# Attention's queues in another order: group shares turned ahead of their half's scores, exponentials by halves, high parts of w1 moved

## What was changed

- TensorE: for each half, the shares are turned, two tiles of scores made, the products of the shares made, then the other two tiles of scores (semaphore `pe_sc`). The turned weights and attended values follow by halves. The `idle_work` in attention is gone; ahead of the first turned rows it is 13 matmuls instead of 6. `turn_rows` signals after its first and after its second four transposes.
- ScalarE: the first half's group exponential stands before the second half's gelu, the second's after it, so functions change more often. The pieces of w1 stand elsewhere: 12 to 15 all behind the second norm. `high_rows(0)` stands before `mixed_weights()`. A square root of one element (`warm`) stands before the last eviction of weights.
- VectorE: shares by halves, `weights(0)` ahead of the second half's mask, and one instruction per half spreads the weights where there were four.

The diff, cut to its core; definitions whose body is as before are left out:

```diff
...
             def high_rows(f, bank_a):
-                act.wait_ge(S["pe_hT"], f + 1)
+                act.wait_ge(S["pe_hT"], 2 * f + 1)
                 act.activation(tah[:, cols[f]], bank_a, ACT.Copy).then_inc(S["a_t"], 1)
+                act.wait_ge(S["pe_hT"], 2 * f + 2)
...
                 if f == 0:
+                    high_rows(0, b7)
                     mixed_weights()
-                    high_rows(0, b7)
                     high_w1(2)
...
-            for f in range(2):
+            def take_q(f):
...
-                if f == 0:
-                    high_rows(1, b4)
...
-                if f == 0:
-                    take_values(0)
-                    high_w1(4)
-                    high_w1(5)
-            act.wait_ge(S["s_alpha"], 16)
-            act.activation(sig[:, 1:2], sig[:, 0:1], ACT.Exp, scale=-1.0).then_inc(S["a_sig"], 1)
-            for f in range(2):
+            def group_exp(f):
...
-            high_w1(6)
-            high_w1(7)
-            for f in range(2):
...
-            take_values(1)
-            act.wait_ge(S["v_sig"], 1)
-            act.wait_ge(S["p_hb"], 2)
-            for f in range(2):
+            def share_values(f):
...
-            high_w1(8)
-            high_w1(9)
-            for f in range(2):
...
-                if f == 0:
-                    high_w1(10)
-                    high_w1(11)
-                    high_w1(12)
-                    high_w1(13)
+            take_q(0)
+            take_k(0)
+            high_rows(1, b4)
+            group_gelu(0)
+            take_values(0)
+            take_q(1)
+            act.wait_ge(S["s_alpha"], 16)
+            act.activation(sig[:, 1:2], sig[:, 0:1], ACT.Exp, scale=-1.0).then_inc(S["a_sig"], 1)
+            group_exp(0)
+            take_k(1)
+            group_gelu(1)
+            take_values(1)
+            take_groups(0)
+            group_exp(1)
+            act.wait_ge(S["v_sig"], 1)
+            act.wait_ge(S["p_hb"], 2)
+            share_values(0)
+            share_values(1)
+            high_w1(4)
+            take_groups(1)
+            high_w1(5)
+            score_exp(0)
+            high_w1(6)
+            high_w1(7)
+            take_weights(0)
+            high_w1(8)
+            high_w1(9)
+            score_exp(1)
+            act.activation(warm[:, :], cst[:, C_ONE:C_ONE + 1], ACT.Sqrt)
+            take_weights(1)
             for f in range(2):
                 deviation(f, f + 4)
                 act.wait_ge(S["v_nmr"], f + 3)
                 norm_rows(hb, f)
-                act.wait_ge(S["pe_h2T"], f + 1)
+                if f == 0:
+                    high_w1(10)
+                    high_w1(11)
+                act.wait_ge(S["pe_h2T"], 2 * f + 1)
                 act.activation(hnTa[:, cols[f]], (b7, b4)[f], ACT.Copy).then_inc(S["a_hT"], 1)
-            high_w1(14)
-            high_w1(15)
+            for c in range(12, 2 * E):
+                high_w1(c)
...
+            low_heads(0)
+            low_rows(1, b4)
+            groups_less_max(0)
+            group_shares(0)
+            low_heads(1)
...
+            groups_less_max(1)
+            group_shares(1)
...
-            def masked_scores(f):
+            def masked_groups(f):
                 dve.wait_ge(S["pe_gw"], f + 1)
...
                 dve.sem_inc(S["v_gwm"], 1)
+            def masked_scores(f):
+                dve.wait_ge(S["pe_sc"], f + 1)
                 link(dve.scalar_tensor_tensor(tt[:, half[f], :], (b7, b4)[f].rearrange("p (t n) -> p t n", n=P), SCALE,
                                               gwm[:, half[f], :], ALU.mult, ALU.mult))
...
-                for t in range(f * HALF, (f + 1) * HALF):
-                    ins = dve.tensor_tensor(Aw[:, t, :].rearrange("p (b n) -> p b n", n=PLACES),
-                                            ct[:, t, :].unsqueeze(1).broadcast_to([P, P // PLACES, PLACES]),
-                                            diag.rearrange("p (b n) -> p b n", n=PLACES), ALU.mult)
-                ins.then_inc(S["v_A"], 1)
+                spread = [P, HALF, P // PLACES, PLACES]
+                dve.tensor_tensor(Aw[:, half[f], :].rearrange("p t (b n) -> p t b n", n=PLACES),
+                                  c.unsqueeze(2).broadcast_to(spread),
+                                  diag.rearrange("p (b n) -> p b n", n=PLACES).unsqueeze(1).broadcast_to(spread),
+                                  ALU.mult).then_inc(S["v_A"], 1)
+            masked_groups(0)
             masked_scores(0)
             less_max(0)
+            weights(0)
+            masked_groups(1)
             masked_scores(1)
-            weights(0)
             less_max(1)
             weights(1)
...
-            idle_work(b7, 6)
-            turn_rows(0, 1, b6).then_inc(S["pe_hT"], 1)
...
+            idle_work(b7, 13)
+            turn_rows(0, 1, b6, "pe_hT")
...
-            for f in range(2):
+            def turn_groups(f):
+                pe.wait_ge(S["v_gw"], f + 1)
+                pe.wait_ge(S["a_q"], f + 3)
+                for t in range(HALF):
+                    mm = pe.transpose((b0, b1)[f][0:GROUPS, tok(t)], gw[:, f * HALF + t, :], ident)
+                mm.then_inc(S["pe_gwT"], 1)
+            def scores(f, tiles):
                 pe.wait_ge(S["a_q"], 2 * f + 2)
                 pe.wait_ge(S["v_qk"], f + 1)
-                for t in range(HALF):
+                for t in tiles:
                     T = f * HALF + t
                     dst = (b7, b4)[f][:, tok(t)]
                     pe.matmul(dst, q0[:, tok(T)], k0[:, tok(T)], start=True, stop=False)
-                    pe.matmul(dst, q1[:, tok(T)], k1[:, tok(T)], start=False, stop=True)
-            for f in range(2):
-                pe.wait_ge(S["v_gw"], f + 1)
-                if f == 0:
-                    pe.wait_ge(S["a_q"], 4)
-                for t in range(HALF):
-                    mm = pe.transpose((b0, b1)[f][0:GROUPS, tok(t)], gw[:, f * HALF + t, :], ident)
-                mm.then_inc(S["pe_gwT"], 1)
-            for f in range(2):
+                    mm = pe.matmul(dst, q1[:, tok(T)], k1[:, tok(T)], start=False, stop=True)
+                return mm
+            def group_products(f):
                 pe.wait_ge(S["a_gwT"], f + 1)
                 for t in range(HALF):
                     T = f * HALF + t
                     mm = pe.matmul((b6, b5)[f][:, tok(t)], gwT[:, tok(T)], gwT[:, tok(T)], start=True, stop=True)
                 mm.then_inc(S["pe_gw"], 1)
...
-            idle_work(b0, 3)
...
-            for f in range(2):
+            def turn_weights(f):
+                pe.wait_ge(S["v_A"], f + 1)
+                for t in range(HALF):
+                    mm = pe.transpose((b0, b1)[f][:, tok(t)], Aw[:, f * HALF + t, :], ident)
+                mm.then_inc(S["pe_AT"], 1)
+            def shared_values(f):
                 pe.wait_ge(S["v_gwm"], f + 1)
                 pe.wait_ge(S["a_vp"], 2)
                 pe.wait_ge(S["a_vps"], f + 1)
                 for T in range(f * HALF, (f + 1) * HALF):
                     pe.matmul(attended(T), gwm[:, T, :], vps[:, T, :], start=(T % 2 == 0), stop=False,
                               skip_group_check=True)
-            for f in range(2):
-                idle_work(b1, 6 - 4 * f)
-                pe.wait_ge(S["v_A"], f + 1)
-                for t in range(HALF):
-                    mm = pe.transpose((b0, b1)[f][:, tok(t)], Aw[:, f * HALF + t, :], ident)
-                mm.then_inc(S["pe_AT"], 1)
-                if f == 0:
-                    idle_work(b1, 2)
+            def scored_values(f):
                 pe.wait_ge(S["a_AT"], f + 1)
-                pe.wait_ge(S["a_vp"], 2)
-                for t in range(HALF):
-                    T = f * HALF + t
+                for T in range(f * HALF, (f + 1) * HALF):
                     mm = pe.matmul(attended(T), AT[:, T, :], vp[:, T, :], start=False, stop=True,
                                    skip_group_check=True)
                 mm.then_inc(S["pe_o"], 1)
+            for f in range(2):
+                turn_groups(f)
+                scores(f, range(2))
+                group_products(f)
+                scores(f, range(2, HALF)).then_inc(S["pe_sc"], 1)
+            turn_weights(0)
+            shared_values(0)
+            scored_values(0)
+            shared_values(1)
+            turn_weights(1)
+            scored_values(1)
...
```

More of the change, by code:

```diff
@@ L147, in tower @@
         sd = sb("sd", [P, TILES])
+        warm = sb("warm", [P, 1])
         nmr = sb("nmr", [P, TILES])
@@ L265, in tower @@
             p_cw pe_wtab v_wslot d_base p_tabr v_gid v_gwm a_vps a_g a_hi v_blk a_tabr a_top v_top a_hn
-            v_nmr v_hnb v_var a_sd v_off""".split()
+            v_nmr v_hnb v_var a_sd v_off pe_sc""".split()
         S = {n: sem(n) for n in names}
@@ L579, in take_values, with take_k, group_gelu @@
                                ACT.Copy).then_inc(S["a_vp"], 1)
-            for f in range(2):
+            def take_q(f):
```

(53 more changed lines are left out.)

## What the kernel has to compute

```python
def attn(x, W_qkv, b_qkv, W_proj, b_proj, W_gp, alpha):
    q, k, v = split(x @ W_qkv + b_qkv)
    scores = einsum('bnd,bmd->bnm', q, k) * d ** -0.5
    gw = softmax(gelu(v @ W_gp), axis=-1)              # group shares, 49 groups
    group_weight = einsum('bng,bmg->bnm', gw, gw)
    scores = softmax(scores * group_weight, axis=-1)
    a = sigmoid(alpha)
    return ((1 - a) * scores + a * group_weight) @ v @ W_proj + b_proj

h = tok(x)
h = h + attn(layernorm(h))
h = h + ffn(layernorm(h))    # gate, top 2 of 8 experts: gelu(x @ w1[e] + b1[e]) @ w2[e] + b2[e], and a recurrence
```

## The kernel as it stood

| | us |
|---|---|
| median of 3 runs (lowest to highest) | 239.63 (239.37 to 240.85) |
| the profiled execution: its own time | 239.7 |
| its span in the trace | 237.9 |
| TensorE (PE) busy | 203.9 (86%) |
| VectorE (DVE) busy | 139.0 (58%) |
| ScalarE (ACT) busy | 91.9 (39%) |
| GpSimd (POOL) busy | 80.6 (34%) |

### Its profile

The page is one execution under the profiler, slowest core; times in us unless marked ns, Lnnn a source line. Parts: engine busy times, 40 slices in busy tenths (PEclk is TensorE's granted clock), DMA queues, the critical chain, the costliest instruction groups (busy, mean ns, idle before and its releaser), DMA issues.

```text
span 237.9 us, 4122 instructions
## 1 busy us (share of the span) xinstructions
PE 203.9 (86%) x1179; PEld 174.6 (73%) x1180; DVE 139.0 (58%) x471; ACT 91.9 (39%) x214; POOL 80.6 (34%) x85
## 2 busy tenths in 40 slices
PE   8899999589998669968782999999999999999830
PEld 8899984259876447623472989999999999999730
DVE  5999987884529846489586244444444444444500
ACT  2351443779744374410541113334334433353300
POOL 6000071354111110411731015644666455644250
PEclk9999999799999979587696789999999999999995
DMA  6999506963799996989110041232221322333100
GB/s 199 305 380 410 113 0 244 352 134 68 129 206 239 243 162 148 268 218 372 50 37 18 0 149 19 44 46 33 33 36 35 45 36 33 49 36 44 18 5 5
DMA packets 19492, 29.51 MB, mean 124 GB/s; under 512 B 3017, under 2 KB 14279, under 8 KB 19480
## 3 DMA queue, kind: packets, MB, share of 16 engines
q1 hardware_dynamic: 14632, 20.95, 28.1%
q0 software_dynamic: 4848, 8.41, 22.4%
HBM read 21.42 MB, written 3.54 MB: 105 GB/s over the span
## 4 chain that ended last, share of the span: by engine, by line
PE 50%; DVE 24%; DMA 11%; ACT 4%; issue 3%; SPq 3%; POOL 1%; DVEq 0%; POOLq 0%
PE psE L1362 17%; DMA w1bl<-in_w_dram 7%; PE psT L1355 5%; PE psT L1342 3%; DVE early L711 3%; DMA attn<-in_mult_w_dram 3%; PE psT L1344 3%; PE psT L1343 3%; PE psT L1348 3%; PE psT L1349 3%; DVE early L725 3%; DVE early L717 2%; PE psT L1118 2%; SPq L308 2%; DVE bn L789 1%
## 5 line engine op out<-in xcount | busy, mean ns | idle before, releaser
L1362 PE MATMUL psE<-attn,qk 128*128 x240 | 46.6, 348 | 5.9 <-DVE qk L1042 5.9
L1362 PEld LDWEIGHTS psE<-attn,qk 128*128 128x128 f32 x240 | 41.2, 201 | 7.5 <-issue 6.6
L664 ACT ACTIVATE qk<-psT 128x384 f32<-128x384 f32 x40 | 19.2, 479 | 55.5 <-PE psT L1355 55.5
L1042 DVE COPY qk<-psT 128x384 f32<-128x384 f32 x40 | 20.4, 552 | 15.2 <-PE psT L1355 15.2
L1138 PE MATMUL psT<-early,X 128*128 128x193 f32 (+1 forms) x128 | 22.2, 327 | 0.0
L1138 PEld LDWEIGHTS psT<-early,X 128*128 128x128 f32 (+1 forms) x128 | 21.1, 190 | 0.0
L1342 PE MATMUL psT<-w1ah,xan 128*128 x40 | 18.0, 450 | 2.0 <-ACT xbh L661 1.7
L428 POOL DMA_INDIRECT xg<-hn_rows,gid x10 | 9.8, 984 | 28.7 <-PE bank L1336 18.8
L1118 PE MATMUL psT<-offb 128*128 128x512 bf16 x51 | 17.5, 489 | 0.0
L1035 DVE SCALAR_TENSOR_TENSOR xal<-bank,xan 128x128 fp32r<-128x128 f32 x21 | 6.1, 291 | 17.8 <-ACT xbb L657 17.7
L1355 PE MATMUL psT<-cst,qk 128*128 128x128 f32 x120 | 16.3, 272 | 0.0
(11 more groups left out here) (339 smaller groups left out, 431.0 us busy)
## 6 DMA issues: line engine op xcount, KB each, us to landing
attn<-in_w_dram SPq DMA_DIRECT2D x8, 576.0 KB, 6.2
X<-in_pixels_dram SPq DMA_DIRECT2D x6, 512.0 KB, 11.2
w1al<-in_w_dram SPq DMA_DIRECT2D x4, 768.0 KB, 7.9
w1al<-w1ah POOLq DMA_DIRECT2D x4, 768.0 KB, 7.9
w1bl<-in_w_dram SPq DMA_DIRECT2D x8, 384.0 KB, 14.0
attn<-in_mult_w_dram SPq DMA_DIRECT2D x6, 480.0 KB, 9.9
w1bl<-w1bh POOLq DMA_DIRECT2D x4, 384.0 KB, 7.3
X<-in_pixels_dram SPq DMA_DIRECT2D x2, 384.0 KB, 7.7
```

Of the source, the lines that this page charges most:

```text
L1042: dve.tensor_copy(hT[:, 3 * part:3 * part + 3, :].rearrange("p c n -> p (c n)"), (b2k, b3)[part][:, 0:FH]).then_inc(S["v_hgT"], 1)
L1362: mm = pe.matmul(b4[:, 0:D], hT[:, c, :], w2s[:, bass.ds(e * FC + c, 1), :], start=(c == 0), stop=(c == FC - 1))
```

## Timing with the edit

The kernel now needs 0.59% more time.

The changed kernel takes 241.56 us (median of 10 runs, 240.15 to 242.71) where the kernel before, run beside it, takes 240.23: a ratio of 1.0059, 95% interval 1.0035 to 1.0084. It is slower by 0.6%, where 233.2 us was forecast. The ratios here leave out executions that show a lower granted clock and a longer time than the others, so they need not equal the quotient of the medians beside them. The profiled execution took 241.54 us, its span is 239.7 us, 1.8 us longer than the span before.

What follows compares the result with a forecast made beforehand. The prediction took the engines' queues around attention, not their busy time, as the bound. Gains of 4.6 + 2.6 = 7.2 us, less 0.8 us for transfers, gave 239.6 - 7.2 + 0.8 = 233.2 us, range 230.8 to 236.8.

Steps and rivals of the forecast that it cites:

- Attention's order: Around attention: scores behind each half's shares, exponentials by halves, conversions 12 to 15 behind the norms; second norm starts 7.2 us earlier.
- first term: In attention, the mask of half one follows right behind the shares of half two, ready at about 66.4: 4.6 us earlier.
- The second: Second block: ScalarE's wait behind a w1 conversion before turning to the second weights goes, 2.6 us.
- Two more table loads: Between gelu and exponential on ScalarE: 2.56 us, already held in the replay, in waits for TensorE.
- The slack of 2.7 us: Before the first expert block: it starts at 116.79, and w2's last load lands at 114.1 at the latest.
- The loads' release moves with the chain: w2's loads ahead of the expert blocks: released as the chain moves, with 0.8 us taken off for conversions 12 to 15.
- The transfers named: Two accumulating transfers of w1 conversions 12 to 15, sent into the same stretch as w2's loads; 0.8 us taken off.
- The rival priced at 242.5 us: Transfers do not move, start gains at most 2.7 us, low parts and table loads cost over 5; slower had chance 0.04.

## Looking back

### Why the prediction was wrong: the transfers did not move with the chain

The main cause: the expert blocks cannot start before all of w2 (the experts' second weights) has landed, and the change moved w2's landing from 113.8 to 116.63 us, though its first load went out 6.7 us sooner. With only the wait for w2 moved to the first product that reads it, the changed kernel takes 234.58 instead of 241.56 us: this wait took the whole gain. For the later landing, the runs point to pieces 4 to 7 of w1 (the experts' first weights, which ScalarE splits into high parts): the change converts them later. Their two accumulating transfers of 768 KB, started by GpSimd, left at 70.2 and 72.3 us instead of 60.1 and 66.2. The DMA engines then stood nearly idle from 59 to 65 us (mean busy share 0.11 instead of 0.64), in the last hole ahead of some 50 us in which they are nearly always busy, and the work came back in front of w2. With pieces 4 to 9 converted later in the kernel before (the two transfers at 76.0 and 77.6 us, later even than in the changed kernel), w2 landed at 119.90 and the kernel took 244.78 instead of 240.48 us. With the two transfers left out of the changed kernel, w2 landed at 112.77 us and the kernel took 236.69 us. What is not shown is the reverse: with the two transfers sent early again in the changed kernel, ten executions spread from 237.24 to 245.47 us and decide nothing.

Point by point:

- **Attention's order, 7.2 us forecast at the second norm: right.** The rows of its second half are made 6.65 us sooner (85.12 against 91.77). The forecast's first term was 4.6 us, for the mask of the scores of the first half of the tokens; measured 3.9 (67.08 against 70.97). The second was 2.6 us for a w1 conversion in the way of the second weights; these were evicted 2.68 us after TensorE had turned them (82.18 to 84.86) and are now evicted 0.03 us after (77.96 to 77.99), so 2.65 us went. Attention also began 0.90 us later in this execution (the same VectorE instruction at 37.83 before and 38.73 after), so counted from there the gain is larger by that.
- **Two more table loads, priced at nothing beyond the 7.2 us: right.** They stand at 61.26 and 64.39 us with 1.28 us each. The first hides in the wait for the values' product, which ends 0.32 us later; the second does not, VectorE waits 1.67 us for the second half's exponential behind it. The shares of half two are ready at 67.04 us (66.68 + 0.36), where 66.4 was replayed.
- **The slack of 2.7 us between w2 and the first block: too large by 1.7.** The prediction took 116.79 less a landing at 114.1 at the latest. W2 landed at 113.8, but after the landing TensorE's queue needs another 1.98 us before the first rows are turned, the same in each of the four kernels whose first block waits for w2. That leaves 1.0 us, so w2 became the bound as soon as the chain gained more than that.
- **"The loads' release moves with the chain", minus 0.8 us: the step that failed.** The release of the first load did move by 6.65 us. But in the changed kernel the loads are held up while they are sent, not by their release. Followed through the two traces, the first load leaves 6.65 us sooner (86.64 against 93.29), the two small copies between the loads 5.35 sooner (92.86 against 98.21), the last six loads 2.68 sooner (98.56 against 101.24), and the last load 1.90 us later (108.31 against 106.41). It also takes 0.90 us longer to land, and 0.98 us of slack are used up. The first block thus starts 1.82 us later. The term that the prediction set to 0.8 us was 6.65 + 1.82 = 8.5 us.
- **The transfers named were the wrong ones, as far as tried.** The prediction looked at pieces 12 to 15 of w1, whose transfers meet w2's loads. That of 14 and 15 had met them before as well (sent at 96.4, now at 90.7). With pieces 12 and 13 sent out at 82.8 us rather than 89.3 (and 10 and 11 at 79.7 rather than 83.5), w2 landed 0.14 us sooner and the time stayed (ratio to the kernel before 1.0054, like the change's own 1.0059). Those that mattered were 4 to 7, far ahead of w2, whose going left the engines idle from 59 to 65 us. Pieces 14 and 15 by themselves were not tried.
- **The rival priced at 242.5 us had half of the mechanism.** Its first half, "transfers do not move at all", is what happened, and w2 even landed 2.8 us later. Its second half, a cost of over 5 us by late low parts of w1 and table loads, did not: with the wait for w2 moved the kernel took 234.58 us. So its 242.5, close to the 241.56 measured, was close by luck. Slower was given a chance of 4%. What would have raised it was in the profile before: the DMA share averages 0.99 over 62 to 114 us, with one clear gap (0.27 from 92 to 94 us), so a stream of loads that starts earlier had little room in which to end earlier.
- That the wait moved in the kernel before brings nothing (239.52 us, ratio 0.9977, interval 0.9939 to 1.0015) shows that the 5.9 us of gain with the wait moved in the changed kernel (234.58 against 240.48) are the change's own: hidden, not absent. Forecast were 6.4 at the end.

How the 8.5 us divide among causes is not settled. The two transfers of pieces 4 to 7 account for 3.9 us of w2's landing in the changed kernel. The small copies between SyncE's loads, which hold its queue 2.7 us longer, were not tried apart. Part of it may be the 0.90 us by which attention began later in this execution. VectorE's recurrence ends 3.35 us later than before (the instruction behind it starts at 130.91 against 127.56) and the span only 1.8 us; where the loop of blocks makes up the difference was not followed.

### What to carry to other kernels

Before counting a gain of the compute chain, look at the DMA share up to the next point where the chain waits for a load: where it is near 1 almost throughout (0.99 here), ask whether that landing can move at all. Here it moved when bytes were taken out (3.9 us sooner without two transfers) and when transfers were held back past an idle stretch (6.1 us later), and not when two were sent earlier within the busy stretch (0.14 us). So work that releases a transfer (here ScalarE's copies) is worth placing with an eye to where the DMA engines are idle; that putting it back wins the time here is likely and not shown. And where a bulk load is waited for ahead of a loop, waiting at the first instruction that reads it was worth 7.0 us here (241.56 to 234.58), where the load was late, and nothing where it was not (240.01 to 239.52).

### What the runs showed of the hardware

- The same loads can hold the queue that sends them for very different times. SyncE's issue of one 576 KB load of w2 took 597 ns in the middle before and 2107 ns after, and the two copies of 4 KB between them held its queue for 5.66 us instead of 2.99 (the two lines after stand below). The DMA share alone does not tell which it will be: it was 1.08 from 104 to 110 us before and 1.10 after. What in the engines' backlog does it is not shown.

```profile
86.64 6.17 SPq L321 DMA_DIRECT2D attn<-in_w_dram  x2
92.86 5.66 SPq L329 DMA_DIRECT2D v<-vT  x2
```

- Loads of w2 with little beside them ran at 369 GB/s (110 to 113 us after), loads of w1 with accumulating transfers beside them at 217 GB/s (65 to 92 us after), at a DMA share of 1.08 and 1.05. The share says that the engines are taken, not how much they move.
- TensorE's granted clock was 0.50, the lower of its two levels (1.2 and 2.4 GHz), from 102 us on in the changed kernel, after 1.34 us of work in the 2 us before and ahead of the stall, and it stayed there from 110 to 116 us (0.93 us of work in 6 us) and from 116 to 122. With only the wait for w2 moved, it was 0.50 from 104 to 110 us too, but 1.00 from 116 to 122, after 4.25 us of work from 110 to 116. So the stall costs a second time: ten products of the first block stand at 0.32 us each in the chain after (121.11, 121.43, 121.75 us), and the same lines at 0.18 us from start to start in the timeline before (118.45, 118.63, 118.81 us), where the clock was 0.95.

  The Trainium skill, page "TensorE: Matmul & The Clock Gate", section "Part 1: The HAM clock gate", names the same two levels and says that the idle engine falls to the lower one. The trace of the kernel with pieces 10 to 13 sent earlier agrees: no product ran from 110 to 116 us, where the clock was 0.81 on average, and it was 0.50 from 116 to 122.
